# Packed weight arrays, dense features turned back on TensorE, and the first two layer 0 row sums in 512 columns

### What is the reference?

```python
def layer0(x, adj, W, b):
    A = (adj != 0)
    return A @ (x @ W + b) / A.sum(axis=0)[:, None]

def layer1(x, adj, ptr, Wq, bq, Wk, bk, Wv, bv):
    graph = searchsorted(ptr, arange(4096), side='right') - 1
    mask = graph[:, None] == graph[None, :]
    q, k, v = x @ Wq.T + bq, x @ Wk.T + bk, x @ Wv.T + bv
    a = where(mask, q @ k.T / 16, 0)
    s = (a + adj + adj) * where(mask, 1, -1e6)
    return (softmax(s) * mask) @ v

x = layernorm(x + layer0(x, adj, W0, b0))
out = layernorm(x + layer1(x, adj, ptr, Wq, bq, Wk, bk, Wv, bv))
```

### What does the change do?

- The layer 0 weight and its bias, repeated over the partitions, come in one array (`first`); the query, key and value weights with the query and key biases in another (`second`); the value bias comes repeated over the partitions. These are 3 loads instead of 8.
- The dense features are no longer loaded a second time untransposed. The transposed chunks 0 to 3 are now loaded into the place of `xk`, kept there, turned back by TensorE (8 transposes a chunk, into PSUM banks 6 and 7, at four places of the product order) and copied by ScalarE to `xk`. Slots 0 and 1 of the ring are therefore not used by the transposed chunks, and the first two adjacency chunks wait for nothing.
- Row chunks 0 and 1: each matmul takes the high and the low part of `hid` together, 512 columns into a whole PSUM bank, so that 16 matmuls do the work of 32. Four banks hold one row chunk (before, two), both row chunks use the same four, ScalarE copies the high halves to `y`, and VectorE adds the low halves. The last chunk of row chunk 1 runs in another order, so that two banks are done halfway through it. Row chunks 2 and 3 stay as they were.

```diff
-def gnn_then_graph_attention(nc, x, x_t, adj_t, adj_own, node, W0, b0, ptr, Wq, bq, Wk, bk, Wv, bv, out):
+def gnn_then_graph_attention(nc, x, x_t, adj_t, adj_own, node, ptr, first, second, bv, out):
...
-    X_AT = 2
+    TURN_AT = [("product", 1, DG + 1), ("product", 1, DG + 2), ("product", 1, DG + 3), ("product", 3, 0)]
+    TURNED_AT = [("degree", DG + 2, 0), ("degree", DG + 3, 0), ("product", 3, 0), ("product", 3, 1)]
...
-        w_in = sbs("w_in", [P, 4, KT, F], F32)
+        first_in = sbs("first_in", [P, KT * F + F], F32)
+        second_in = sbs("second_in", [P, 3 * KT * F + 2 * KT], F32)
         hsum = sbs("hsum", [P, 2, GT, F], F32)
-        vecs = sbs("vecs", [P, 8], F32)
-        b0b = sbs("b0b", [P, F], F32)
-        sbs("fill_s", [P, (DT + QT) * F - 4 * KT * F - 2 * GT * F - 8 - F], F32)
+        vecs = sbs("vecs", [P, KT], F32)
+        sbs("fill_s", [P, (DT + QT) * F - 4 * KT * F - F - 2 * GT * F - 3 * KT], F32)
...
-            words = raw_words[:, g * KT * CW:(g + 1) * KT * CW]
+            if g < DG:
+                words = xk[:, GT * g:GT * (g + 1), :].rearrange("p t f -> p (t f)")
+            else:
+                words = raw_words[:, g * KT * CW:(g + 1) * KT * CW]
...
-        SUMS_BANK = (0, 2, 2, 0)
+        SUMS_BANK = (0, 0, 2, 0)
...
+        X_BANK = 6
...
-            sp.dma_start(w0f, W0.rearrange("(k p) f -> p k f", p=P)).then_inc(w0_loaded, 16)
+            sp.dma_start(first_in[:], first).then_inc(first_loaded, 16)
             for g in range(GROUPS):
                 sp.dma_start(xt_in(g), x_t[g]).then_inc(xt_loaded[g], 16)
-                if g == 0:
-                    sp.dma_start(b0b[:], b0[None, :].to_broadcast((P, F))).then_inc(b0_loaded, 16)
-            for w, dram in ((wq_in, Wq), (wk_in, Wk), (wv_in, Wv)):
-                sp.dma_start(w, dram.rearrange("(k p) f -> p k f", p=P)).then_inc(weights_loaded, 16)
-            with nc.allow_non_contiguous_dma("short columns"):
-                sp.dma_start(bq_in, bq.rearrange("(k p) -> p k", p=P)).then_inc(weights_loaded, 16)
-                sp.dma_start(bk_in, bk.rearrange("(k p) -> p k", p=P)).then_inc(weights_loaded, 16)
+            sp.dma_start(second_in[:], second).then_inc(weights_loaded, 16)
+            sp.dma_start(bvs[:], bv).then_inc(bv_loaded, 16)
...
-                    else:
+                    elif n >= QT:
                         sp.wait_ge(xt_lo_ready, GROUPS // RAW * (n + 1))
...
-                    if n == X_AT:
-                        for group in LARGE:
-                            sp.dma_start(xk[:, GT * group:GT * (group + 1), :], x[group]).then_inc(x_loaded, 16)
...
+            def layer0_wide(k, r, g):
+                pe.wait_ge(at_ready, k + 1)
+                if (r, g) == (1, 0):
+                    pe.wait_ge(sums_free, 2)
+                if (r, g) == (1, GROUPS - 1):
+                    steps = [(q, t) for t in range(GT) for q in range(GT)]
+                else:
+                    steps = [(q, t) for q in range(GT) for t in range(GT)]
+                for q, t in steps:
+                    first, final = g == 0 and q == 0, g == GROUPS - 1 and q == GT - 1
+                    last = nc.tensor.matmul(ps[:, t, :], at[:, k % AT, q, t * P:(t + 1) * P], hid[:, GT * g + q, :],
+                                            start=first, stop=final)
+                    if final and r == 1 and t == 1:
+                        last.then_inc(half_summed, 1)
+                last.then_inc(at_used, 1)
...
+                def turn_x(r):
+                    if r == 0:
+                        pe.wait_ge(weights_split, 1)
+                    else:
+                        pe.wait_ge(x_turned, r)
+                    for q in range(GT):
+                        for k in range(KT):
+                            last = nc.tensor.transpose(ps[:, X_BANK + q // 2, (q % 2) * F + k * P:(q % 2) * F + (k + 1) * P],
+                                                       xt_in(r)[:, k, q * P:(q + 1) * P], ident[:])
+                    last.then_inc(x_ps, 1)
...
-                        pe.wait_ge(sums_free, 2 if r == DG - 1 else 4)
+                        pe.wait_ge(sums_free, 3 if r == DG - 1 else 4)
+                    if ("product", r, g) in TURN_AT:
+                        turn_x(TURN_AT.index(("product", r, g)))
                     if (r, g) == (2, DG):
-                        pe.wait_ge(weights_split, 1)
+                        pe.wait_ge(x_turned, DG)
...
+                    if r < 2:
+                        layer0_wide(k, r, g)
+                    else:
+                        layer0_products(k, SUMS_BANK[r], g)
...
+                def take_high(r):
+                    for h in range(QT):
+                        if (r, h) == (1, 0):
+                            act.wait_ge(half_summed, 1)
+                        else:
+                            act.wait_ge(at_used, LAST[r] + 1)
+                        nc.scalar.copy(y[:, GT * r + QT * h:GT * r + QT * (h + 1), :],
+                                       ps[:, QT * h:QT * (h + 1), 0:F]).then_inc(high_sums, 1)
...
+                    if item in TURNED_AT:
+                        r = TURNED_AT.index(item)
+                        act.wait_ge(x_ps, r + 1)
+                        nc.scalar.copy(xk[:, GT * r:GT * (r + 1), :],
+                                       ps[:, X_BANK:X_BANK + 2, :].rearrange("p b (t f) -> p (b t) f", f=F)).then_inc(x_turned, 1)
                     if item == ("own", DG, DG - 1):
                         weights_high()
-                        take_sums(0)
+                        take_high(0)
                     if item == ("product", 3, 0):
-                        take_sums(1)
+                        take_high(1)
...
+                def add_sums(r, h):
+                    dve.wait_ge(high_sums, QT * r + h + 1)
+                    rows = y[:, GT * r + QT * h:GT * r + QT * (h + 1), :]
+                    tt(rows, ps[:, QT * h:QT * (h + 1), F:2 * F], rows, ALU.add).then_inc(sums_free, 1)
...
+                    if item == ("own", DG, DG - 1):
+                        add_sums(0, 0)
+                        add_sums(0, 1)
                     if item == ("product", 1, DG):
                         weights_low()
+                    if item == ("product", 3, 0):
+                        add_sums(1, 0)
+                    if item == ("product", 3, 1):
+                        add_sums(1, 1)
                     if item == ("product", 2, 2):
                         degrees_counted(0)
                         degrees_counted(1)
-                        dve.wait_ge(x_loaded, 16 * DG)
+                        dve.wait_ge(x_turned, DG)
```

More of the change, by code:

```diff
@@ L222, in gnn_then_graph_attention @@
         gid_row = raw_words[:, RT * P:RT * P + N]
-        wq_in, wk_in, wv_in, w0f = (w_in[:, q] for q in range(4))
-        bq_in, bk_in, bb_in = vecs[:, 0:2], vecs[:, 2:4], vecs[:, 4:6]
+        w0f, b0b = first_in[:, 0:KT * F].rearrange("p (k f) -> p k f", f=F), first_in[:, KT * F:KT * F + F]
+        wq_in, wk_in, wv_in = (second_in[:, q * KT * F:(q + 1) * KT * F].rearrange("p (k f) -> p k f", f=F) for q in range(3))
+        bq_in, bk_in = (second_in[:, 3 * KT * F + q * KT:3 * KT * F + (q + 1) * KT] for q in range(2))
+        bb_in = vecs[:]
         res, fin = y[:, 0:2 * QT, :], y[:, 2 * QT:4 * QT, :]
@@ L246, in gnn_then_graph_attention @@
         xt_loaded = [sem(f"xt_loaded{g}") for g in range(GROUPS)]
-        x_loaded = sem("x_loaded")
-        b0_loaded = sem("b0_loaded")
+        x_ps = sem("x_ps")
+        x_turned = sem("x_turned")
+        bv_loaded = sem("bv_loaded")
         late_loaded = sem("late_loaded")
-        w0_loaded = sem("w0_loaded")
+        first_loaded = sem("first_loaded")
         w0_split = sem("w0_split")
@@ L271, in gnn_then_graph_attention @@
         own_counted = sem("own_counted")
+        half_summed = sem("half_summed")
+        high_sums = sem("high_sums")
         sums_free = sem("sums_free")
@@ L425, in _ @@
                         sp.dma_start(xk[:, DT:DT + QT, :], x[DG, :, 0:QT, :]).then_inc(late_loaded, 16)
-                        sp.dma_start(bvs[:], bv[None, :].to_broadcast((P, F))).then_inc(late_loaded, 16)
                         sp.wait_ge(resid, DT - GT)
@@ L629, in weight_products @@
             def weight_products():
-                pe.wait_ge(weights_loaded, 16 * 5)
+                pe.wait_ge(weights_loaded, 16)
                 pe.wait_ge(ones_ready, 1)
@@ L823, in _ @@
                         transpose_keys(2)
-                    layer0_products(k, SUMS_BANK[r], g)
+                    if r < 2:
+                        layer0_wide(k, r, g)
+                    else:
+                        layer0_products(k, SUMS_BANK[r], g)
                     if (r, g) == (0, GROUPS - 1):
@@ L930, in _ @@
         def _(act):
-            act.wait_ge(w0_loaded, 16)
+            act.wait_ge(first_loaded, 16)
             nc.scalar.copy(w0_hi[:], w0f).then_inc(w0_split, 1)
```

(20 more changed lines are left out.)

### Where does the old version spend its time?

The page is one execution under the profiler, slowest core; times in us unless marked ns, Lnnn a source line. Parts: engine busy times, 40 slices in busy tenths (PEclk is TensorE's granted clock), DMA queues, the critical chain, the costliest instruction groups (busy, mean ns, idle before and its releaser), DMA issues.

```text
span 263.5 us, 4461 instructions; the slowest of 8 cores (257.3 to 263.5 us)
## 1 busy us (share of the span) xinstructions
PE 229.4 (87%) x1710; PEld 222.3 (84%) x1710; DVE 163.2 (62%) x291; ACT 145.7 (55%) x371; POOL 53.2 (20%) x58
## 2 busy tenths in 40 slices
PE   6599999999999999899559999999977749898870
PEld 6598999999999999899559999998966749787860
DVE  2459795535542553243338887648677884899484
ACT  2356628913799561398886359333525245967500
POOL 1049999000000000000000220003005220570002
PEclk9689999999979999999959999999997797997795
DMA  6998999999999989999999999999799899930002
GB/s 107 300 330 264 311 299 323 332 335 341 332 279 321 354 305 276 308 336 341 335 343 323 308 351 317 332 310 353 239 277 317 277 135 252 365 159 1 0 5 85
DMA packets 14877, 71.66 MB, mean 272 GB/s; under 512 B 1922, under 2 KB 5250, under 8 KB 7810
## 3 DMA queue, kind: packets, MB, share of 16 engines
q1 hardware_dynamic: 14850, 71.31, 85.4%
HBM read 70.78 MB, written 0.52 MB: 271 GB/s over the span
## 4 chain that ended last, share of the span: by engine, by line
PE 50%; DMA 19%; DVE 16%; ACT 8%; issue 3%; POOL 3%; SPq 1%; DVEq 0%; POOLq 0%; ACTq 0%
PE ps L658 25%; DMA raw<-in_adj_t 13%; PE ps L602 12%; PE ps L674 7%; DMA sc<-in_adj_own 4%; ACT counted_edges L979 3%; DVE least L1229 3%; PE ps L753 3%; DVE at L1159 2%; DMA raw<-in_x_t 2%; DVE xT_lo L1151 2%; POOL hid L505 1%; DVE own_at L1203 1%; ACT xT_hi L938 1%; ACT sc L1016 1%
## 5 line engine op out<-in xcount | busy, mean ns | idle before, releaser
L658 PE MATMUL ps<-hid,at 128*128 128x256 f32 x1024 | 126.1, 285 | 6.8 <-DVE at L1159 6.7
L658 PEld LDWEIGHTS ps<-hid,at 128*128 128x128 f32 x1024 | 125.0, 194 | 7.5 <-issue 6.0
L1159 DVE TENSOR_SCALAR at<-raw 128x2048 fp32r<-128x2048 f32 x32 | 40.7, 1271 | 44.4 <-DMA raw<-in_adj_t 38.4
L979 ACT ACTIVATE counted_edges<-raw 128x512 uint8<-128x512 f32 x64 | 39.5, 619 | 35.8 <-DVE raw L1209 35.6
L979 ACT ACTIVATE counted_edges<-at 128x512 uint8<-128x512 f32 x72 | 44.5, 621 | 18.9 <-DVE at L1159 18.1
L542 POOL TENSOR_TENSOR rstd<-xmean,consts 128x4 f32<-128x4 f32 (+1 forms) x5 | 4.0, 802 | 147.1 <-DVE xmean L1252 147.1
L505 POOL TENSOR_TENSOR hid<-hsum,hid 128x512 fp32r<-128x512 f32 x16 | 28.6, 1832 | 15.2 <-ACT hid L947 15.2
L1209 DVE TENSOR_SCALAR raw<-raw 128x2048 f32<-128x2048 f32 (+1 forms) x17 | 19.7, 1161 | 14.4 <-DMA raw<-in_adj_t 14.2
L674 PE MATMUL ps<-hid,own_at 128*128 128x256 f32 x128 | 21.0, 336 | 8.2 <-DVE own_at L1203 8.2
L674 PEld LDWEIGHTS ps<-hid,own_at 128*128 128x128 f32 x128 | 20.0, 242 | 9.0 <-DVE own_at L1203 9.0
L602 PE MATMUL ps<-w_hi,xT_hi 128*128 128x256 f32 x64 | 14.4, 309 | 4.5 <-DVE xT_lo L1151 4.4
(11 more groups left out here) (178 smaller groups left out, 289.9 us busy)
## 6 DMA issues: line engine op xcount, KB each, us to landing
raw<-in_adj_t SPq DMA_DIRECT2D x49, 1024.0 KB, 10.9
raw<-in_adj_own SPq DMA_DIRECT2D x6, 1024.0 KB, 14.7
raw<-in_x_t SPq DMA_DIRECT2D x8, 512.0 KB, 10.0
xk<-in_x SPq DMA_DIRECT2D x4, 512.0 KB, 7.5
sc<-in_adj_own SPq DMA_DIRECT2D x4, 512.0 KB, 10.0
raw<-in_adj_t SPq DMA_DIRECT2D x3, 512.0 KB, 6.5
y<-in_adj_t SPq DMA_DIRECT2D x3, 512.0 KB, 14.2
out<-y SPq DMA_DIRECT2D x2, 256.0 KB, 2.4
```

The source lines that it names most:

```text
L658: last = nc.tensor.matmul(ps[:, bank + t // 2, (t % 2) * F:(t % 2 + 1) * F], at[:, k % AT, q, t * P:(t + 1) * P], hid[:, GT * g + q, half ...
L979: last = nc.scalar.activation(counted_edges[:, q, :], edges[:, q, :], ACT.Copy, accum_out=degp[:, GT * g + q, r:r + 1])
L1159: ts(at[:, k % AT], raw[:, n % RAW], 0.0, None, ALU.not_equal).then_inc(at_ready, 1)
```

### What were the times without the change?

| | |
|---|---|
| device time, median of 3 runs (lowest to highest) | 267.21 us (266.98 to 268.49) |
| the profiled execution: its own time | 265.28 us |
| its span on the slowest core (core 3) | 263.5 us |
| spans of the 8 cores | 257.3 to 263.5 us |
| busy: TensorE matmul, weight load | 229.4 us (87%), 222.3 us (84%) |
| busy: VectorE, ScalarE, GpSimd | 163.2, 145.7, 53.2 us |
| DMA | 71.66 MB in 14877 packets, mean 272 GB/s |
| chain that ended last | TensorE 50%, DMA 19%, VectorE 16%, ScalarE 8% |

### Faster or slower?

Run time went down by 1.4%.

| | before | changed |
|---|---|---|
| device time, median | 267.37 us (266.98 to 268.49, 4 runs) | 263.93 us (263.42 to 264.35, 4 runs) |
| ratio, 95% interval | | 0.986 (0.982 to 0.990) |
| the profiled execution: its own time | 265.28 us | 264.09 us |
| its spans on the 8 cores, their mean | 257.3 to 263.5, 260.4 us | 258.3 to 262.2, 259.7 us |

The change takes off 3.4 us. The two profiled executions differ by only 1.2 us, because that of the kernel before was 2 us faster than the median of its runs.

A forecast was written before the change was run, and what follows sets the result against it. DMA and TensorE were taken to alternate as the limit; 6.3 us of transfer removed, 5 us kept, TensorE about even with 0.5 us of bank waits, so row chunk 2 starts 5 us earlier: 262.2 us, range 258.8 to 267.2.

The forecast's parts named there:

- DMA and TensorE take turns as the limit: TensorE from 37.2 us, DMA from around 96 to 133.0 us, TensorE again from 134.5 to about 176 us.
- A 512-column product at 227 ns against 120 ns for one of 256: Layer 0 products: 16 wide matmuls replace 32 per product chunk; sixteen chunks save 3.2 us on TensorE.
- TensorE comes out even: Up to row chunk 2: 3.2 us saved, 3.5 us added; TensorE alone arrives at about 129 us, 0.3 us later.
- the wait for free sum banks: New waits on TensorE before row chunk 2, claimed to cost about 0.5 us; copies and additions lie in idle time.
- The two terms that were to cancel: On TensorE: wide matmuls save 3.2 us; four times eight transposes at 0.87 us add 3.5 us.
- Five of 6.3 us kept by the ring: At 133 us, 5 us of the 6.3 us transfer saving remains; row chunk 2's data arrive at about 128 us.
- Passed on to the end: Row chunk 2 starts at 129.5 instead of 134.5 us; all 5 us reach the end, giving 262.2 us.
- The base: Starting point at row chunk 2: transfer lands at 133.0 us, TensorE idles 5.86 us and starts at 134.5 us.
- The strongest way to be slower: Ring takes the whole lead, four ScalarE copies delay counts in the DMA-bound stretch: plus 4.2, 271.4 us; slower 0.09.

The follow-up runs named there:

- the first six profiles: One profile each: kernel before (265.3 us), it unedited again (268.8), changed (264.1), 1.84 MB loaded again (266.6), 256 columns again (267.4), all slots free (263.6).
- the second profile of the kernel before: Kernel before run again with no edit; profiled execution 268.8 us, median 267.67 us, ratio 1.002 (0.999 to 1.005).
- the changed kernel again: Changed kernel rerun with no edit; median 272.26 us, some cores at a granted clock of about 0.85, so compared with nothing.
- the one with VectorE's order changed: Changed kernel with VectorE converting (3, 1) before adding the first half of row chunk 1's sums; median 273.33 us, some cores at lower clock, compared with nothing.

### Why the forecast came out near, and where it missed

**What was forecast.** 262.2 us, 5 us less: DMA and TensorE take turns as the limit; 6.3 us of transfer are removed and 5 of them kept; TensorE by itself comes out even; row chunk 2 starts at 129.5 us instead of 134.5; the 5 us pass on to the end. (Chunks of the adjacency stream are named below by row chunk and group in brackets; the mean core is the mean of the eight in one profile.) Measured: 263.93 us against 267.37 us, a ratio of 0.986 (0.982 to 0.990), 3.4 us less.

**The main cause.** Removing the second load of the features (2.1 MB) puts the adjacency stream ahead, and the 512-column sums let TensorE start row chunk 1 early enough to carry that lead through the ring of four slots; neither half by itself gave a gain clear of noise. With 1.84 MB of the removed loads put back and the 512-column sums kept, the kernel took 267.28 us, a ratio of 1.000 (0.996 to 1.005) to the kernel before. With the sums in 256 columns again and the loads left out, it took 266.13 us, 0.999 (0.995 to 1.002). With both it is 0.986.

| ratio to the kernel before | features loaded twice | features loaded once |
|---|---|---|
| sums in 256 columns | 1 | 0.999 (0.995 to 1.002) |
| sums in 512 columns | 1.000 (0.996 to 1.005) | 0.986 (0.982 to 0.990) |

The 0.986 comes from other runs than the two ratios beside it. The nearest kernel timed together with those two, the changed one with all four slots free from the start, had 0.992 (0.988 to 0.996). The mean span of the eight cores, over the runs that the ratios use, orders them the same way: 262.4 us before, 262.5 with the loads back, 261.8 with 256 columns, 259.9 with all slots free, and 259.8 for the changed kernel in its own four runs. So some 0.6 us of the 2.6 may belong to the smaller traffic alone; the rest needs both.

The reason is the ring of four slots. A load removed at 27 us puts the adjacency stream ahead, by 3.7 us at the sixth chunk (landed at 47.7 us against 50.7 and 52.1 us in two profiles of the kernel before). That lead must get through a stretch, 80 to 100 us, in which slots are freed at the pace of TensorE's products and of the counts. With 512 columns row chunk 1 starts at 77.6 us on the mean core and the lead comes through: chunk (1, 7) landed at 102.8 us against 105.8 and 107.4, and (2, 0) at 127.9 against 130.9 and 132.9. With 256 columns it starts at 80.0 us, the DMA's busy share between 88 and 98 us is 0.90 instead of 0.99, and (1, 7) lands at 105.6, (2, 0) at 131.0 us, as in the faster of the two profiles of the kernel before. With the loads put back, the data are late whatever TensorE does.

Only part of the 2.4 us between 77.6 and 80.0 us is the columns themselves: row chunk 0 takes 1.68 us longer in 256 columns, and on five of that kernel's eight cores the granted clock was at its lower level for a few us, from between 71.3 and 72.5 us on, which made the 64 products behind it 1.5 us longer. Three cores with 512-column sums and the features loaded once, on which the clock fell in this place, also started row chunk 1 late, at 79.4 to 80.4 us, and had (2, 0) land at 129.1 to 130.7 us. No run holds the width and the clock apart, so how much of the 256-column kernel's loss is the fall stays open.

**DMA and TensorE take turns as the limit: right up to row chunk 2.** TensorE stood idle for 5.1 to 6.6 us ahead of row chunk 2 on all cores in both profiles of the kernel before, and for at most 1.2 us in the changed kernel.

**A 512-column product at 227 ns against 120 ns for one of 256: right.** 128 of them took 29.04 us, 226.9 ns each; the 256-column ones 30.72 us for 256, 120 ns each. By the Trainium skill, TensorE: Matmul & The Clock Gate, in the section Back-to-back issue gap, an isolated matmul of N columns takes N / 2.4 + 2.5 ns, which would be 216 ns and 109 ns, and two of 256 columns would cost only 2.5 ns more than one of 512. For a sustained stream of 512-column matmuls with their weight loads the same section gives about 131 ns. Here, with float32r data and a weight load for each, a 512-column matmul takes 226.9 ns and the difference between the two widths is 13 ns, and the measurement decides.

**TensorE comes out even (0.3 us later, and 0.5 us for the banks): this step failed.** On the mean core TensorE was ready for row chunk 2 at 126.8 and 128.3 us in the two profiles of the kernel before and at 129.7 us in the changed one, 2.1 us later. The mis-sized term is the wait for free sum banks, put at 0.5 us; it is 2.1 to 3.4 us (core 0: 2.39 us). It was taken as covered by ScalarE's idle time; in fact ScalarE first counts chunk (3, 0), 2.56 us, then copies a chunk of the features, 0.99 us, and then the sums, and VectorE adds them, before TensorE may overwrite the banks. Behind the wait the granted clock was at its lower level for a few us on six of the eight cores, for which the forecast had no term. The two terms that were to cancel were right: the wide matmuls save 3.3 us (256 times 13 ns), where 3.2 us was forecast, and eight transposes hold up the products behind them by 0.8 us (on core 0 from 95.37 to 96.16 us), where 0.87 us was forecast. The data were converted at 129.3 us, and TensorE started at 130.0 us: on four of the eight cores the data now waited for TensorE.

**Five of 6.3 us kept by the ring: about right in size, with the wrong idea of how.** The lead at (2, 0) is 4.0 us against the mean of the two profiles of the kernel before (131.9 less 127.9; 3.0 and 5.0 us against each). The forecast had the ring as a loss that the lead passes through; it did not see that the wide matmuls decide whether it passes. It booked their 3.2 us only as payment for the transposes. I also suspected, with the result in hand, that the DMA's pause at 30 to 37 us (share 0.53) had eaten 3 us; with all four slots free from the start, chunk (0, 3) landed 3.8 us earlier, but the stream beyond 95 us did not, and the time was 264.98 us. That idea found no support.

**Passed on to the end: this step failed.** The forecast had row chunk 2 start 5 us earlier and took the kernel as bound by TensorE from there on, so that all 5 us would reach the end. Row chunk 2 started 3.4 us earlier (130.0 us against 132.4 and 134.4), and the mean span is 2.7 us shorter. In between TensorE is not what counts. Its first four chunks of row chunk 2 were done 5.1 us earlier (146.0 us against 150.1 and 152.0): in the kernel before the granted clock fell to its lower level in the wait ahead of row chunk 2 on all cores of both profiles, and these four chunks took 17.6 us there against 16.0 us. But TensorE then waits 1.2 to 1.9 us for the conversion of (2, 4), and the lead is down to 1.6 us when it starts (2, 6).

What carries the lead is another path: (2, 2) lands, VectorE takes up the layer norm of the first row chunks, converts (2, 4) and (2, 5) between its steps, 5 and 7 us after they have landed (at 147.3 and 152.2 us on the mean core, landed at 141.9 and 145.3), and the load of (2, 6) waits for that last conversion. From the landing of (2, 2) to the issue of (2, 6) it is 17.9 to 18.3 us on all 48 cores of the first six profiles, with either width and with or without the loads. So the lead at (2, 2), 2.7 us (135.5 us against 137.1 and 139.3), is what arrives there, and the mean span shows the same 2.7 us, though (2, 6) itself, whose load took 9.4 us against 7.9 and 8.4, lands only 1.5 us earlier. This is read from the traces and was not tried by a run.

Between (2, 0) and (2, 2) 1.3 us of lead are lost. The loads of (2, 1) and (2, 2) wait for degree chunks that ScalarE counts late: it starts (5, 1) 3.7 us after its landing (122.5 against 118.7 us), before 1.3 us. The DMA share between 124 and 131 us is 0.91 in the mean of the cores, 1.00 in the second profile of the kernel before. The chain shows what stands ahead of these counts: the wait for the sum banks, the product (3, 0), the conversion of (3, 3) that needs its buffer, and three counts in a row. Converting (3, 1) earlier, which is not on that chain, moved the conversion by 2.7 us and the counts by no more than 0.3 us. That the bank wait is the cause of these 1.3 us is read from the chain and was not tried by a run of its own.

**The base, and some luck.** The forecast was worked out from the slowest core of one execution (row chunk 2 at 134.5 us). The mean core of that execution had its data converted at 132.3 us, of the second one at 134.2 us. Differences of 2 us between executions of the same kernel are more than half of the gain. On the slowest core of the changed kernel's profile row chunk 2 did start at 129.5 us, the forecast figure, but that is the slowest core against the slowest core of two single executions; by the same comparison the span went from 263.5 to 262.2 us, 1.3 us. That 5 us were forecast and 3.4 us measured, with a failed step in the middle and one at the end, is nearness in the number more than in the working.

**The strongest way to be slower**, the ring taking all and copies delaying counts, for 271.4 us: both parts exist, at a smaller size. With the narrow sums the ring took most of the lead; and late counts did cost lead.

**The packed arrays** moved nothing that can be seen: the first layer 0 product starts at 36.5 us on the mean core against 36.3 us before. They were not undone by themselves.

### What carries over to other kernels?

In a stream through a ring, a saved transfer is a lead that has to be carried to the place where somebody waits for it; look for the stretches on the way where slots are freed at the pace of an engine, since here the saving passed only where that engine was early as well. Two changes that each measure as next to nothing can be worth about a per cent together, so an undo of each half should be run before one of them is thrown out. And when sums get fewer spare banks, cost the path that empties them in the order of each engine's queue, not by the engine's idle share. A constant distance between two events over all profiles, as the 18 us from one landing to a later load here, finds the path that a lead must travel.

### What did the runs show of the hardware?

- The granted clock fell to its lower level (1.2 of 2.4 GHz) for a few us from between 70 and 74 us on in 12 of 24 cores whose first sums ran in 256 columns (two profiles of the kernel before and the one with narrow sums), and in 4 of 34 where they ran in 512 (the changed kernel, the one with loads put back, the one with all slots free, and the cores at the usual clock in the changed kernel again and in the one with VectorE's order changed). TensorE had no gap ahead of it; it had come from row chunk 0 through 32 short matmuls of the weights. It lengthened the 64 own products from 7.78 to 9.25 us.
- With all eight cores streaming, a core's 1 MB chunks land every 3.0 to 3.3 us, 320 to 340 GB/s. By the Trainium skill, DMA: Bandwidth & Descriptors, in the section Bandwidth, each of two cores that stream from one HBM domain gets about 358 GB/s; the mean of the eight cores stays below that, 340 GB/s from 124 to 131 us of the second profile of the kernel before, while a single 6.5 us slice of one core reaches 369 GB/s (the kernel with all slots free).
- TensorE's wait of 5.1 to 6.6 us ahead of row chunk 2 in the kernel before brought the granted clock to its lower level on all 16 cores, from within the wait until TensorE had been at work again for some us; the 128 products behind it took 17.6 us in the mean, in the changed kernel, without the wait, 16.0 us. Behind its wait of 2.1 to 3.4 us for the sum banks in the changed kernel the clock was at that level for a while on 6 of 8 cores.
- An adjacency chunk that finds the queue nearly empty takes 6.8 us from issue to landing ((0, 2), issued at 26.6 and landed at 33.4 us on the mean core), against 10.1 us in the median, so a slot must come free some 7 us before its data are wanted.
